# Graph layers on one core: row sums of the adjacency and the first aggregation put into one stage, with rows and units alternating in the DMA queue

## What was changed

The two stages become one. The queue loads eight row halves (128 rows x 2048, 1 MB), and then a unit and a row half in turn; units go through six buffers and row halves through five, two of them in the ring and three in `work`. The units come group by group, (g, c) with c inside, where they came chunk by chunk. The degrees are made for one group of 512 nodes at a time, when its four row tiles are summed, and the group's support is scaled then. The sum of chunk c stays in PSUM bank c over all eight groups. TensorE multiplies each unit as it was loaded, in f32 and with the unit as the weights: 16 matmuls of 128 columns; no high and low parts are made, and the sums come out with the nodes on the partitions and aren't turned. All layer norms of the first layer are made at the start, from statistics of all 32 tiles at once; the bias of the projection is added by VectorE and not by a matmul. The first four row tiles are summed by ScalarE alone. During the last group, the layer norm, the turn and the projection of each chunk follow its last unit at a distance of two and three units. x is loaded in two halves, and the weights of the GRU cells behind the ninth unit.

```diff
...
+        def block_unit(g, c):
+
+            return g * C + c
+
+        def row_half(t, half):
+
+            slot = (2 * t + half) % ROW_SLOTS
+            if slot < G - UNIT_SLOTS:
+                return ring[:, (UNIT_SLOTS + slot) * UNIT:(UNIT_SLOTS + slot + 1) * UNIT]
+            slot -= G - UNIT_SLOTS - 1
+            return work[:, slot * UNIT:(slot + 1) * UNIT]
+
+        def row_summed(t, half):
+
+            if t < Q:
+                return s_dega, 2 * t + half + 1
+            return (s_dega, t + Q + 1) if half else (s_degd, t - Q + 1)
+
+        def block_slot(g, c):
+
+            n = block_unit(g, c)
+            return n % UNIT_SLOTS, 16 * (n // UNIT_SLOTS + 1)
...
+            def load_row(r):
+
+                t, half = r // 2, r % 2
+                if r >= ROW_SLOTS:
+                    sp.wait_ge(*row_summed((r - ROW_SLOTS) // 2, (r - ROW_SLOTS) % 2))
+                sp.dma_start(row_half(t, half),
+                             rows_d[t * P:(t + 1) * P, half * UNIT:(half + 1) * UNIT]).then_inc(s_rows[r % G], 16)
+
+            def load_unit(u):
+
+                g, c = u // C, u % C
+                n, slot = c * G + g, u % UNIT_SLOTS
+                if u >= UNIT_SLOTS:
+                    sp.wait_ge(s_mm["agg0"], u - UNIT_SLOTS + 1)
+                sp.dma_start(ring[:, slot * UNIT:(slot + 1) * UNIT],
+                             cols_d[n * P:(n + 1) * P, :]).then_inc(s_unit[slot], 16)
+
+            for r in range(2 * Q):
+                load_row(r)
+            for u in range(C * G):
+                load_unit(u)
+                if u + 2 * Q < HALVES:
+                    load_row(u + 2 * Q)
+                if u == G:
+                    sp.dma_start(gru[:, :], gru_d).then_inc(s_gru, 16)
+
+
...
+            def row_sum(t, half=1):
+
+                act.wait_ge(s_rows[2 * (t % Q) + half], 16 * (t // Q + 1))
+                _, count = row_summed(t, half)
+                if count > 1:
+                    act.wait_ge(s_dega, count - 1)
+                act.activation(work[:, 0:UNIT], row_half(t, half), ACT.Copy,
+                               accum_out=degp[:, 2 * t + half:2 * t + half + 1]).then_inc(s_dega, 1)
+
+            def degree_root(g):
+
+                act.wait_ge(s_degs, g * DEG_STEPS + DEG_ROOT)
+                d = deg[:, :].rearrange("p (s t) -> p s t", t=T)[:, :, g * Q:(g + 1) * Q]
+                act.activation(d[:, 3:5, :], d[:, 1:3, :], ACT.Sqrt).then_inc(s_degr, 1)
+
+            def support_hT(c):
+
+                act.wait_ge(s_hturn["deg"], c + 1)
+                if c >= 3:
+                    act.wait_ge(s_proj["deg"], c - 2)
+                act.activation(first_hT[c % 3], bank[c % 4][:, :], ACT.Relu).then_inc(s_hT["deg"], 1)
+
+            row_sum(0, 0)
+            row_sum(0, 1)
+            act.wait_ge(s_ln["deg"], 3)
+            act.activation(first_rstd[:, T:2 * T], first_rstd[:, 0:T], ACT.Sqrt).then_inc(s_root["deg"], 1)
+            row_sum(1, 0)
+            for c in range(C):
+                support_hT(c)
+                if c + 3 < 2 * Q:
+                    row_sum((c + 3) // 2, (c + 3) % 2)
+            degree_root(0)
+            for g in range(1, G):
+                for q in range(Q):
+                    row_sum(g * Q + q)
+                degree_root(g)
+
+            def layer_hT(c):
+
+                act.wait_ge(s_hturn["agg0"], c + 1)
+                act.wait_ge(s_proj["deg"] if c == 0 else s_proj["agg0"], c if c else C)
+                act.activation(hT[:, :], bank[c][:, :], ACT.Relu).then_inc(s_hT["agg0"], 1)
+
+            for c in range(C):
+                if c > 2:
+                    project_keep("agg0", c - 3)
+                if c > 1:
+                    layer_hT(c - 2)
+                root("agg0", c)
+            project_keep("agg0", C - 3)
+            layer_hT(C - 2)
+            project_keep("agg0", C - 2)
+            layer_hT(C - 1)
+            project_keep("agg0", C - 1)
+            act.wait_ge(s_bn, 2)
+            act.activation(bnmv[:, 3:4], bnmv[:, 2:3], ACT.Sqrt).then_inc(s_bnroot, 1)
...
+            def row_sum(t):
+
+                dve.wait_ge(s_rows[2 * (t % Q)], 16 * (t // Q + 1))
+                dve.tensor_reduce(degp[:, 2 * t:2 * t + 1], row_half(t, 0), AX.X, ALU.add).then_inc(s_degd, 1)
+
+            def degrees(g):
+
+                s = Steps(dve, s_degs, DEG_STEPS, g)
+                for half in range(2):
+                    dve.wait_ge(*row_summed((g + 1) * Q - 1, half))
+                tiles_ = slice(g * Q, (g + 1) * Q)
+                parts = degp[:, :].rearrange("p (t h) -> p h t", h=2)
+                d = [deg[:, i * T + g * Q:i * T + (g + 1) * Q] for i in range(5)]
+                both = deg[:, :].rearrange("p (s t) -> p s t", t=T)[:, :, tiles_]
+                s.link(dve.tensor_tensor(d[0], parts[:, 0, tiles_], parts[:, 1, tiles_], ALU.add))
+                s.link(dve.tensor_scalar(d[0], d[0], 1.0, None, ALU.add))
+                dve.tensor_scalar(d[2], d[0], 1.0e-30, None, ALU.max)
+                s.inc(dve.scalar_tensor_tensor(d[1], d[0], 0.0, d[0], ALU.is_equal, ALU.add))
+                dve.wait_ge(s_degr, g + 1)
+                s.link(dve.reciprocal(both[:, 5:7, :], both[:, 3:5, :]))
+                dve.scalar_tensor_tensor(dinv0[:, tiles_], d[0], 0.0, both[:, 5, :], ALU.not_equal, ALU.mult)
+                s.link(dve.scalar_tensor_tensor(dinv1[:, tiles_], d[0], 0.0, both[:, 6, :], ALU.is_gt, ALU.mult))
+                s.done()
+                dve.wait_ge(s_pkeep["deg"], g + 1)
+                dve.tensor_tensor(per_tile(reg1[:, g * W:(g + 1) * W]), per_tile(reg3[:, g * W:(g + 1) * W]),
...
+            for t in range(T):
+                if t % (T // 2) == 0:
+                    dve.wait_ge(s_xin[t // (T // 2)], 16)
+                last = dve.bn_stats(first_stats[:, t * 6:(t + 1) * 6], x[:, t * P:(t + 1) * P])
+            s.link(last)
+            for t in range(T):
+                last = dve.bn_aggr(first_mv[:, 2 * t:2 * t + 2], first_stats[:, t * 6:(t + 1) * 6])
+            s.link(last)
+            s.inc(dve.tensor_scalar(first_rstd[:, 0:T], first_mv[:, 1:2 * T:2], EPS, None, ALU.add))
+            constants()
+            dve.wait_ge(s_root["deg"], 1)
+            s.link(dve.reciprocal(first_rstd[:, 2 * T:3 * T], first_rstd[:, T:2 * T]))
+
+            def support_keep(c):
+
                 dve.wait_ge(s_proj["deg"], c + 1)
...
+                dve.tensor_tensor(per_tile(reg3[:, c * W:(c + 1) * W]), per_tile(bank[4 + c % 4][:, :]),
+                                  spread(b0all, Q, 1), ALU.add).then_inc(s_pkeep["deg"], 1)
+
+            for c in range(C):
+                for t in range(c * Q, (c + 1) * Q):
+                    last = dve.tensor_scalar(reg2[:, t * P:(t + 1) * P], x[:, t * P:(t + 1) * P],
+                                             first_mv[:, 2 * t:2 * t + 1], first_rstd[:, 2 * T + t:2 * T + t + 1],
+                                             ALU.subtract, ALU.mult)
+                s.inc(last)
+                if c > 2:
+                    support_keep(c - 3)
             s.done()
-
...
+            for c in range(C - 3, C):
+                support_keep(c)
+            degrees(0)
+            for g in range(1, G):
+                for q in range(Q):
+                    row_sum(g * Q + q)
+                degrees(g)
+
+            def layer_stats(c):
+
+                dve.wait_ge(s_pkeep["agg0"], c + 1)
+                dve.bn_stats(bnst[:, 6 * c:6 * c + 6], reg3[:, c * W:(c + 1) * W]).then_inc(s_bnstat, 1)
+
+            for c in range(C):
+                s = Steps(dve, s_ln["agg0"], LN_STEPS["agg0"], c)
+                dve.wait_ge(s_mm["agg0"], block_unit(G - 1, c) + 1)
+                for q in range(Q):
+                    xq = x[:, c * W + q * P:c * W + (q + 1) * P]
+                    last = dve.scalar_tensor_tensor(xq, bank[c][:, q * P:(q + 1) * P],
+                                                    dinv0[:, c * Q + q:c * Q + q + 1], xq, ALU.mult, ALU.add)
+                s.link(last)
+                norm_in(s, c)
+                if c > 3:
+                    layer_stats(c - 4)
+                if c > 1:
+                    dve.wait_ge(s_hturn["agg0"], c - 1)
+                s.inc(norm_out(s, "agg0", c, c + 1, layer_hn(c)))
+                s.done()
+            for c in range(C - 4, C):
+                layer_stats(c)
...
+            def support_turn(c):
+
+                pe.wait_ge(s_ln["deg"], LN_FIRST + c + 1)
+                if c >= 4:
+                    pe.wait_ge(s_hT["deg"], c - 3)
+                turn(bank[c % 4], reg2[:, c * W:(c + 1) * W]).then_inc(s_hturn["deg"], 1)
+
+            def support_project(c):
+
+                pe.wait_ge(s_hT["deg"], c + 1)
+                if c == 2:
+                    pe.wait_ge(s_dw, 2)
+                if c >= 4:
+                    pe.wait_ge(s_pkeep["deg"], c - 3)
+                for q in range(Q):
```

(186 more changed lines are left out.)

94 lines of the change are left out of this document (15 added, 79 removed).

## The computation

```python
# layer 0
adj = adj + eye(N)
deg = adj.sum(axis=1)
d = where(isinf(deg ** -0.5), 0, deg ** -0.5)
x = x + (d[:, None] * adj * d[None, :]) @ (h @ W.T + b)        # h = relu(layernorm(x))
# layer 1: the same degrees; the projection is normalised over all nodes first
s = h @ W.T + b
s = (s - mean(s, axis=0)) / (std(s, axis=0, ddof=1) + 1e-6)
x = x + adj_norm @ s
# layer 2: attention over the nonzeros of adj; layer 3: three attention heads and two GRU cells
```

## Where the time went without the edit

| | before |
|---|---|
| median of 3 runs | 2068.22 us (2066.27 to 2068.49) |
| the profiled execution | 2069.2 us, its span 2067.4 us |
| PE busy | 1848.6 us (89%) |
| DVE busy | 1662.5 us (80%) |
| ACT busy | 1482.7 us (72%) |
| `ring<-in_adj_rows` | 32 transfers, 2048.0 KB each, median 17.0 us from issue to landing |
| `ring<-in_adj_units` | 320 transfers, 1024.0 KB each, median 4.9 us |
| mean granted TensorE clock | 0.98 |

### Its profile

How to read it: one execution, slowest core, us unless ns; L and a number is a source line. 1 busy time by engine, 2 the same in 40 slices (tenths; PEclk the granted TensorE clock), 3 DMA queues, 4 the chain that set the end, 5 groups by cost and what they waited for, 6 DMA issues and landing times.

```text
span 2067.4 us, 22984 instructions
## 1 busy us (share of the span) xinstructions
PE 1848.6 (89%) x8237; PEld 1243.8 (60%) x8237; DVE 1662.5 (80%) x2326; ACT 1482.7 (72%) x1824; POOL 13.3 (1%) x15
## 2 busy tenths in 40 slices
PE   2335999789998999989999989989999999999998
PEld 1223888568887999975555546645555555554554
DVE  4658988698886888887887863399898898989987
ACT  3445666456667999988877730199898898988984
POOL 0000000000010000000000000000000000000000
PEclk9999999899998999989999999999999999999999
DMA  9999898578884776659998969723334333335230
GB/s 389 429 428 387 324 342 340 197 279 317 317 318 181 263 257 247 257 180 360 353 352 338 352 230 394 246 97 112 112 128 133 137 114 116 117 113 167 97 97 21
DMA packets 84161, 497.96 MB, mean 241 GB/s; under 512 B 8737, under 2 KB 12834, under 8 KB 38738
## 3 DMA queue, kind: packets, MB, share of 16 engines
q1 hardware_dynamic: 79730, 494.33, 63.8%
q10 hardware_dynamic: 4320, 2.20, 0.4%
HBM read 456.55 MB, written 39.94 MB: 240 GB/s over the span
## 4 chain that ended last, share of the span: by engine, by line
PE 60%; DVE 15%; ACT 11%; DMA 8%; issue 5%; SPq 0%; DVEq 0%; ACTq 0%
PE bank L1814 17%; DMA ring<-in_adj_rows 7%; PE bank L1626 5%; PE bank L1628 5%; PE bank L1627 5%; PE bank L1788 4%; ACT work L682 4%; ACT work L677 3%; PE bank L1700 2%; PE bank L1822 2%; PE bank L1821 2%; PE bank L1823 2%; DVE work L1468 2%; DMA ring<-masks 2%; DVE a_lo L1048 1%
## 5 line engine op out<-in xcount | busy, mean ns | idle before, releaser
L1814 PE MATMUL bank<-work,reg 128*128 128x512 f32 x760 | 362.0, 601 | 14.3 <-DVE ring L1419 7.9
L833 ACT ACTIVATE work<-x,e 128x512 f32<-128x512 f32 x552 | 355.1, 709 | 0.4 <-PE bank L1823 0.4
L1468 DVE TENSOR_TENSOR work<-work,ring 128x1536 f32<-128x1536 f32 x184 | 322.1, 1754 | 9.2 <-ACT work L833 9.0
L1048 DVE TENSOR_TENSOR a_lo<-ring,a_hi 128x2048 fp32r<-128x2048 f32 x128 | 292.5, 2302 | 30.9 <-ACT a_hi L626 30.1
L626 ACT ACTIVATE a_hi<-ring 128x2048 fp32r<-128x2048 f32 x128 | 244.3, 1913 | 77.1 <-PE bank L1628 77.1
L1660 PE MATMUL bank<-reg,ring 128*128 128x129 f32 x2048 | 244.4, 282 | 25.2 <-DVE ring L1162 24.8
L1660 PEld LDWEIGHTS bank<-reg,ring 128*128 128x128 f32 x2048 | 239.4, 197 | 29.5 <-DVE ring L1162 19.0
L1814 PEld LDWEIGHTS bank<-work,reg 128*128 128x128 f32 x760 | 143.6, 191 | 137.0 <-issue 112.8
L1626 PE MATMUL bank<-a_hi,s_hi 128*128 128x512 f32 x512 | 207.4, 405 | 20.5 <-DVE a_lo L1048 20.5
L1628 PE MATMUL bank<-a_hi,s_lo 128*128 128x512 f32 x512 | 202.1, 395 | 0.0
L1627 PE MATMUL bank<-a_lo,s_hi 128*128 128x512 f32 x512 | 200.8, 392 | 0.0
(11 more groups left out here) (273 smaller groups left out, 3045.3 us busy)
## 6 DMA issues: line engine op xcount, KB each, us to landing
ring<-in_adj_units SPq DMA_DIRECT2D x320, 1024.0 KB, 4.9
ring<-in_adj_rows SPq DMA_DIRECT2D x32, 2048.0 KB, 17.0
ring<-masks SPq DMA_DIRECT2D x64, 512.0 KB, 5.1
masks<-work SPq DMA_DIRECT2D x48, 512.0 KB, 9.0
masks<-ring SPq DMA_DIRECT2D x16, 512.0 KB, 9.0
x<-lines SPq DMA_DIRECT2D x8, 768.0 KB, 9.8
ring<-lines SPq DMA_DIRECT2D x8, 768.0 KB, 8.0
h_kept<-reg SPq DMA_DIRECT2D x1, 2048.0 KB, 14.4
```

What stands on the lines that cost most here:

```text
L833: last = act.activation(tiles(n)[:, k * W:(k + 1) * W], guard(c, k), ACT.Sigmoid, bias=e6[:, t * SCORES + k:t * SCORES + k + 1], scale=-1.0)
L1048: dve.tensor_tensor(a_lo[:, ring_at(p, g)], ring[:, ring_at(p, g)], a_hi[:, (g % 4) * UNIT:(g % 4 + 1) * UNIT].bitcast(F32), ALU.subtract) ...
L1468: dve.tensor_tensor(tv, tv, spread(ring[:, ring_at("out", g, q * W, W)], HEADS, 1), ALU.mult).then_inc(s_y, 1)
L1814: return pe.matmul(bank[1 + k][:, :], reg1[:, t * P:(t + 1) * P], tiles(c * T + t)[:, k * W:(k + 1) * W], start=t == 0, stop=t == T - 1)
```

## A guess before measuring

Transfers at 424 GB/s were to bound the merged stage, TensorE its last group; with start and tail the stage took 372 us against 400, 28 us less, minus 2 us for borders: 2042 us, 8 in 10 between 2028 and 2058.

## On the chip

New time over old: 0.9823, so faster.

The kernel after the change takes 2031.61 us (median of 4 runs, 2030.29 to 2032.97) against 2068.35 us of the kernel before (median of 4). The ratio is 0.9823, with a 95% interval from 0.9806 to 0.984: 36.7 us less. The forecast was 2042 us, from 2028 to 2058.

A forecast was written before the change was run, and what follows sets the result against it.

The forecast's parts named there:

- The sum: New stage until the second layer's first turn: 372 us against 400, 28 us less, with 2 us taken off for waits.
- the dropped three-product work: In the new stage: the change reads the same bytes but drops this work; no separate size was given.
- One limit, the transfers, at 424 GB/s: Merged stage: all reads take 318 us, from 9.7 to about 328 us; TensorE, 3.8 us a unit under 4.9, follows.
- The rival: Merged stage: reads at only 381 GB/s, 354 us of transfers plus 30 of stalls, about 2090 us; slower had chance 0.07.
- The start: Stage start: first block waits for eight projections at 0.36 us an instruction, until 50 us; full buffers stop the queue some 4 us.
- The last row half at 312 us: End of the row loads: the last row half was put at 312 us, with TensorE starting the last units some 5 us later.
- The last group: Last eight units: TensorE binds, needing 8 x 3.85 us plus 8 us for turns and projections, until 356 us.
- The tail: From the update of x to the second layer's first turn: 11.6 us as before, perhaps 4 us longer as VectorE lags.
- the 2 us for the borders: At the eight group borders of the new stage: waits take 2 us off the gain.

## Afterwards

### Why the prediction was right, and which of its steps missed

**The main cause.** Before, TensorE was busy for only a third of the first 166 us (13.9 us of 40), while the rows were loaded, and then it worked for 204 us (181.9 to 386.0 us) on the three products. In that stretch it was itself the limit only from 211 us on; in the first 29 us VectorE was, busy for 28.3 us with the low parts and the support:

```profile
182.00:211.00 29.00, 23.03 (x87) 17.04 (x87) 28.28 (x29) 14.62 (x9) 0.00 (x0) 1.00 0.84 331
211.00:386.00 175.00, 175.00 (x817) 143.08 (x817) 153.73 (x188) 113.33 (x81) 0.00 (x0) 1.00 0.89 339
```

After, the multiplications run while rows and units are loaded in turn at 424 GB/s, and the transfers are the only limit until the last row half at 313.3 us. With the rows loaded first and nothing else changed, the kernel takes 2102.76 us, 71.2 us more than the 2031.61 us measured after the change and 33.9 us more than before it. So the gain comes from the overlap: without it the rest of the change, taken together, is a loss. The new f32 multiplication is a cost for TensorE that the overlap hides: 3.81 us for a unit (244.1/64, with the work between) against 3.08 us before (24.63 us for a chunk of eight units). The sum of the forecast counted only the single limit, and rightly; its words named the dropped three-product work beside it, and that isn't what the kernel gained from.

Whether the overlap needed the f32 multiplication stays open, as no run has rows and units in turn with the three products. Worked out from the traces as an estimate, a unit and a row half would take 3.1 us of TensorE, 3.4 us of VectorE (2.29 for the low part and half of a 2.29 us row sum) and 2.9 us of ScalarE (1.91 for the high part and half of a 2.0 us row sum), all under the 4.9 us in which they are loaded; the room for high and low parts beside more buffers isn't counted in that.

The Trainium skill (FP8 and Floating Point Precision, TensorE Precision Notes) has true FP32 in four passes through the array. The traces agree: an f32 matmul of 128 columns takes 0.223 us (3.57/16), as long as one of 512 columns in a high or low part (0.228 us between starts in the trace before).

**One limit, the transfers, at 424 GB/s.** Right. The windows show 424 to 425 GB/s from 20 to 320 us. With the later row halves cut to 128 of their 2048 columns, but every row sum and block left, the kernel takes 1967.43 us, 64.2 us less, so it is the bytes that bind and not the sums, the degree chains or TensorE.

**The rival, rows and units in turn at 381 GB/s, with stalls at each group.** It didn't come. That 381 was worked out from a stretch in which TensorE set the pace and the queue wasn't kept full; divided by the DMA share of that stretch it still wasn't the rate of a full queue, which is 424. At each border TensorE does wait about 3 us for the degrees, but six unit buffers keep the queue full meanwhile.

**The start: first block at 50 us, and the queue standing for some 4 us.** Wrong. The first block started at 43.4 us, and the windows show no gap. The forecast took 0.36 us for each matmul instruction of a projection, from a stretch in which TensorE worked in short bursts, and had the first block wait for all eight projections at that rate. The chain after the change, from 27 to 41 us (start, duration, what ran):

```profile
27.50 2.00 ACT work L612 x2
29.87 2.01 ACT work L612 x2
32.24 2.01 ACT work L612 x2
34.61 1.84 ACT work L612
36.50 0.62 ACT outT L626
37.17 1.16 PE bank L1683 x8
38.33 0.44 PE bank L1616 x4
38.76 1.86 PE bank L1683 x16
```

The instructions take 0.15 us each (1.16/8) and then 0.12 us (1.86/16), and until 37 us TensorE isn't what the chain waits for: ScalarE is, with the row sums that it makes between the chunks, one in 2.37 us. A standing queue is real, only not here: with three unit buffers instead of six it stands for 5.2 us, and the kernel takes 2040.13 us, 8.5 us more.

**The last row half at 312 us.** It landed at 313.3 us, but two errors cancel in that. The 4 us of a standing queue in it never came, and the count of the bytes was short: at 424 GB/s from 9.0 us on it gives 307.6 us, 5.7 us too early. The bytes moved by then, 316 GB/s for 20 us and 424 for 293 us, make 130.6 MB against the 129.4 MB of x, weights, rows and the units ahead; 1.2 MB of units behind it had been moved already, 3 us of it. Most of the rest is x and weights: by 9.0 us only 1.8 MB of their 2.8 MB had been moved (204 GB/s), and the other 0.9 MB took 2 us. This is worked out from the windows and no run was made for it.

**The last group, bound by TensorE.** Right: 317.5 to 355.4 us is 37.9 us, against 39 forecast, and the degrees took 4.3 us, against 5. Its parts are less exact than their sum: the eight units took 28.6 us (8 x 3.57), against 30.8, the turns, projections and own rows 7.4 us, against 8, and 1.9 us went to a stretch at the lower clock, from 318.3 to 321.9 us, that wasn't in the forecast. The trace after shows that chain (start, duration, instruction, idle time before it):

```profile
313.27 1.91 ACT L612 ACTIVATE work<-work 128x2048 f32<-128x2048 f32 x1 [7.80 <-DMA work<-in_adj_rows]
...
316.05 0.21 ACT L619 ACTIVATE reg<-reg 128x8 f32<-128x8 f32 x1 [0.77 <-DVE reg L1036]
...
316.79 0.69 DVE L1043 TENSOR_TENSOR reg<-reg,dinv 128x512 f32<-128x512 f32 x1
317.54 2.60 PEld L1696 LDWEIGHTS bank<-reg,ring 128*128 128x128 f32 x15 [2.97 <-DVE reg L1043]
```

Half of the 4.3 us is the sum of the last row half on ScalarE.

**The tail: 11.6 us from before, and perhaps 4 us more as VectorE lags.** Wrong by 5.1 us: 365.88 - 355.42 = 10.5 us against 15.6 forecast. The stretch from before was right in size: from the update of x to the first turn it took 11.3 us (365.88 - 354.58). What failed is the 4 us, as VectorE doesn't lag, and 0.8 us more, as the update starts before TensorE's last projection of the group is done. VectorE starts to update x of the last chunk at 354.58 us, 0.04 us behind the last block. The sum lies with the nodes on the partitions, and neither copy nor turn stands between:

```profile
352.81 1.73 PE L1696 MATMUL bank<-reg,ring 128*128 128x128 f32 x14
...
354.58 1.12 DVE L1093 SCALAR_TENSOR_TENSOR x<-bank,dinv,x 128x128 f32<-128x128 f32 x4 [0.73 <-PE bank L1696]
```

Before, the last product ended at 386.0 us and the update began at 388.4 us (388.46 in the chain of waits), behind the copy, the turn and another chunk's statistics.

**The sum.** 374 us with the 2 us for the borders, against 365.9 us: 5.1 us of the tail, 2 us at the borders (none was lost there) and 1 us of roundings, while the start and the landing cancelled. With 2 us more in later stages this makes the 10 us between 2042 and 2031.6 us. The side and the limits were right, and the time fell in the range. The start and the tail were mis-sized, both on the cautious side, and the moment of the last row half was right by luck.

### What to carry to other kernels

Where one stage fills the DMA queue and the next fills TensorE, the stage put together takes the longer of two sums, the bytes of both at the rate of a full queue (here 304 us, from 9.0 to 313.3 us) and all of TensorE's work in its new form (244 us), plus what can't be overlapped: here the last degrees, the last group and the tail, 53 us. The idle time of TensorE in the first stage, less what the new form costs it, is only an upper bound. Here that was 114 us (166.3 less 52.5 busy) less 40 us (244.1 against 204.1), and the second layer began 34 us earlier. A dearer multiplication (here 3.81 us for a unit against 3.08) is free as long as it stays under the time in which its data arrive (4.9 us), which it doesn't in the last group, and it may remove work elsewhere, here the high and low parts and the turning of sums. Size the buffers for the longest time that the consumer is late, here until its first block, and don't take a rate of the queue from a stretch in which something else set the pace.

### What the runs showed of the hardware that was not expected

After the change the granted clock of TensorE was 1.00 from 20 to 100 us, at 77 and 81 us busy in a hundred, and then 0.96 and 0.94, at 78 and 85. These are means over two levels, 1.2 and 2.4 GHz. In short windows the clock is 0.50 from 120.3 to 123.7 us and in five like stretches, six in all, five of 3.4 us and one of 6.8 us:

```profile
120.20:123.80 3.60, 3.60 (x20) 3.60 (x19) 1.57 (x1) 0.00 (x0) 0.00 (x0) 0.53 1.02 423
```

Each began while TensorE stood for 2.8 to 2.9 us, for the degrees of the next group, or up to 1.5 us behind that. Two other stops of the same length, before the first block and before the second group, had no fall behind them. At half the clock for 24 us TensorE loses some 12 us of work; 10 of them fell while the transfers set the pace and cost nothing, and 1.9 fell in the last group, where TensorE is bound. The same stop of 2.8 us before the first block was followed by the lower clock with the rows cut short and with three unit buffers, and not in the kernel after.

With all rows first the clock was 0.50 while TensorE stood from 60 to 160 us. The first 16 matmul instructions behind that took 3.54 us, where 16 take 1.78 us later. With the rows cut short they took 3.55 us, behind a stop of only 2.8 us. So standing for more than 100 us cost TensorE no more clock than a short stop did, 1.8 us.

The third and fourth layers' code is the same in all five kernels, yet from the last matmul of the third layer to the first of the mask products it took 313.6 us before, 314.0 us after, and 316.8, 317.1 and 317.0 us with all rows first, with the rows cut short and with three unit buffers. The clock shows where. In each of the three slower ones TensorE stood for 2.2 to 2.3 us at one place some 45 us behind the start of that stretch, and then ran at the lower clock for about 6.8 us; with all rows first:

```profile
984.80:991.60 6.80, 6.80 (x24) 4.31 (x24) 5.37 (x11) 5.01 (x4) 0.00 (x0) 0.50 0.80 316
```

That is 3.4 us of work lost. In the other two it stood there for 1.0 to 1.2 us and the clock stayed at 1.00. Why the stop differs from kernel to kernel stays open, so a difference of 3 us between such kernels may come from elsewhere than the edit.

Issued behind a full queue, a unit took 24.3 us from issue to landing and a row half 22.4 to 22.6 us (medians of the first 360 us), against 4.9 us for a unit in the kernel before. The bytes moved no slower, 424 GB/s; the queue was only deeper.
